# A second feed-forward stage rewritten inside the attention block, with key-stack head columns placed by transfers

### What does this kernel compute?

```python
x = x + xattn0(layernorm(x), ctx)
x = x + ffn0(layernorm(x))
x = x + xattn1(layernorm(x), ctx)
x = x + ffn1(layernorm(x))

def ffn1(x):
    logits = x @ Wg.T                        # 8 experts
    top1 = argmax(logits)
    xhat = (x - mean(x)) * rsqrt(var(x) + 1e-5)
    for e in range(8):
        h = gelu((xhat * ln_scale[e] + ln_bias[e]) @ W1[e] + b1[e])   # 128 -> 32
        y += (top1 == e) * (h @ W2[e] + b2[e])                        # 32 -> 128
    return y
```

### What was edited?

The block of the second feed-forward is gone. Its buffers are allocated in the second attention, its weights are loaded ahead of the stacks, folded at step 0, and its first norms run in the steps after the last batch; its work then follows inside the attention's block, unrolled. Only the norm is transposed into channel-major form, and it serves the logits too. The down products give channel-major output of 512 tokens, which ScalarE copies out of PSUM and TensorE transposes back. The bias rows are three bfloat16 parts. Separately, VectorE writes the head columns of slot 0 only, at step -12, and two transfers copy them to the other slots; and TensorE waits for the attention weights at step -12 instead of before the first idle product. The diff, cut:

```diff
@@ attention, sync
+                    if l == 1:
+                        self.ffn1_load(sp)
...
+                        if g == 0:
+                            sp.wait_ge(s["zeroed"], 3)
+                            for slot in range(1, SLOTS):
+                                sp.dma_start(k_stack[STACK_ROWS:P, :, slot], k_stack[STACK_ROWS:P, :, 0],
+                                             ).then_inc(s["head_cols"], 16)
@@ attention, vector
-                    head_columns(0)
...
-                        if t in (-12, -8):
-                            head_columns(t // 4 + 4)
+                        if l == 1 and t == 0:
+                            self.ffn1_weights_dve(dve, TAIL_BANK)
+                        if l == 1 and t >= B:
+                            if t - B < 2:
+                                first_statistics(t - B)
+                            if t - B >= 1 and t - B < 3:
+                                first_norm(t - B - 1)
+                        if t == -12:
+                            head_columns(0)
+                    if l == 1:
+                        first_statistics(2)
+                        self.ffn1_dve(dve, s["x_add"], A_BANK, P2_BANK, TAIL_BANK)
@@ attention, tensor
-                    pe.wait_ge(s["w_in"], 32 if rope else 16)
                     for t in range(FIRST, B + 4):
+                        if t == -12:
+                            pe.wait_ge(s["w_in"], 32 if rope else 16)
...
+                        if l == 1 and t == 0:
+                            self.ffn1_weights_pe(pe, TAIL_BANK)
...
+                    if l == 1:
+                        self.ffn1_pe(pe, s, B_BANK, A_BANK, P1_BANK, P2_BANK, PV_BANK, TAIL_BANK)
@@ new: one step of each engine
+    def ffn1_act(...):
+        copy_xT(0)
+        for t in range(1, G + 2):
+            if t < G:
+                copy_xT(t)
+            if t >= 2:
+                copy_out(t - 2)
+            if t - 1 < G:
+                copy_mask(t - 1)
+                gelu(t - 1)
+    def ffn1_dve(...):
+        def route(g):
+            nc.vector.tensor_reduce(f.top[:], logit, AX, ALU.max)
+            nc.vector.tensor_tensor(f.eq[:], logit, f.top[:].unsqueeze(2).to_broadcast([P, GB, E1]), ALU.is_equal)
+            nc.vector.tensor_tensor(f.eq[:], f.eq[:], f.rank[:].unsqueeze(1).to_broadcast([P, GB, E1]), ALU.mult)
+            nc.vector.tensor_reduce(f.best[:], f.eq[:], AX, ALU.max)
+            nc.vector.tensor_tensor(f.mask[:], f.rank[:]..., f.best[:]..., ALU.is_equal)   # bf16, 4 copies
...
+        for t in range(1, G + 2):
+            if t >= 2:
+                gated(t - 2)
+            if t - 1 < G:
+                route(t - 1)
+            if t + 2 < G:
+                statistics(t + 2)
+            if t + 1 < G:
+                norm(t + 1)
+            if t >= 2:
+                add_x(t - 2)
+    def ffn1_pe(...):
+        def down(g):
+            nc.tensor.matmul(ps[:, DOWN_BANK], f.b2_rows[:], f.maskT[:], start=True, stop=False)
+            for blk in range(NB1):
+                pe.wait_ge(f.s["hm"], NB1 * g + blk + 1)
+                last = nc.tensor.matmul(ps[:, DOWN_BANK], f.w2[:, blk], f.hm[:, blk], start=False, stop=blk == NB1 - 1)
...
+        def back(g):
+            self.transpose_in(pe, BACK_BANK, f.outT[:]).then_inc(f.s["back"], 1)
...
+        transposes(0)
+        for t in range(1, G + 2):
+            if t < G:
+                transposes(t)
+            if t - 1 < G:
+                logits(t - 1)
+            if t >= 2:
+                down(t - 2)
+            if t - 1 < G:
+                transpose_mask(t - 1)
+                up(t - 1)
+            if t >= 2:
+                back(t - 2)
+            if t - 1 < G:
+                spread(t - 1)
```

More of the change, by code:

```diff
@@ L35 @@
 E1, H1 = 8, 32
+NB1 = E1 * H1 // P
 SLOTS = 3
@@ L69, in wait @@
         eng.wait_ge(sem, value)
[L72 to L85, removed]
+class Stage:
+    pass
 class Kernel:
@@ L105, in renew_semaphores @@
         self.nc.all_engine_barrier()
[L107 to L113, removed]
     def sems(self, prefix, names):
@@ L154, in build @@
             self.attention(1)
-            self.ffn1()
     def consts(self):
@@ L199, in attention @@
             t1_q t2_q rot_q t1_k t2_k rot_k high_q high_k rest_q rest_k mid_q mid_k low_q low_k v_out
-            zeroed head_rows p1 negmax nm_zero split_high split nm_tr nm_out
+            zeroed head_rows head_cols p1 negmax nm_zero split_high split nm_tr nm_out
             p2 exps v_zero v_st pv u_out u_tr den y y_tr yT o_mm x_add routed0 routed""")
@@ L241, in attention @@
             rest = [sb(f"rest_{n}", [P, GT]) for n in "qk"]
+            if l == 1:
+                self.ffn1_buffers(sb)
             w_q, w_qs, w_k, w_ks, w_v, w_o = (self.attn_w[:, n] for n in range(6))
@@ L309, in _ @@
                                 stack(g, w, part)
+                    if l == 1:
+                        self.ffn1_store(sp)
                 @block.gpsimd
@@ L394, in _ @@
                             gather(t + GATHER)
+                        if l == 1 and t == 0:
+                            self.ffn1_weights_pool(pool)
+                    if l == 1:
+                        self.ffn1_pool(pool)
                 @block.scalar
@@ L486, in _ @@
                                           ).then_inc(self.cleared_rows, 16)
+                        if l == 1 and t == 4:
+                            self.ffn1_weights_act(act)
+                    if l == 1:
+                        self.ffn1_act(act, B_BANK, A_BANK, P1_BANK, PV_BANK)
                 @block.vector
@@ L577, in _ @@
                     nc.vector.memset(k_stack[0:STACK_ROWS, :, 0].bitcast(F32), 0.0).then_inc(cleared[0], 1)
-                    head_columns(0)
                     if rope:
                         dve.wait_ge(s["w_in"], 32)
+                    if l == 1:
+                        first_statistics, first_norm = self.ffn1_norms(dve, s["x_add"])
                     for t in range(FIRST, B + 4):
@@ L704, in transpose_u @@
                         pe.wait_ge(s["u_out"], b + 1)
+                        if l == 1 and b == 0:
+                            pe.wait_ge(self.f1.s["bias"], 1)
                         wait(pe, s["x_add"], b)
@@ L731, in _ @@
                             if t == 2:
-                                pe.wait_ge(s["zeroed"], 1 + 2 * SLOTS)
+                                pe.wait_ge(s["zeroed"], 3)
+                                pe.wait_ge(s["head_cols"], 16 * (SLOTS - 1))
                             p2(t - 2, 0)
@@ new lines, in ffn1_buffers @@
+    def ffn1_buffers(self, sb):
+        f = self.f1 = Stage()
+        f.s = self.sems("f1", """w_in ranked expand b2_zero b2_hi b2_rest b2_mid b2_low b2_rows w_folded fold_mm bias
+            stats mv veps rstd xh xh_tr xT logit_mm top eq rank best mask mask_tr maskT up gelu spread hm down outT back out""")
+        f.out_dma = [self.sem(f"f1_out_dma{r}") for r in range(2)]
+        f.w1 = sb("f1_w1", [P, E1, H1])
+        f.w1s = sb("f1_w1s", [P, E1, H1])
+        f.lns = sb("f1_lns", [P, E1])
+        f.lnb = sb("f1_lnb", [P, E1])
+        f.b1 = sb("f1_b1", [P, NB1])
+        f.b1e = sb("f1_b1e", [P, NB1])
+        f.w2 = sb("f1_w2", [P, NB1, P])
+        f.b2 = sb("f1_b2", [E1, P])
+        f.b2_rest = sb("f1_b2_rest", [E1, P])
+        f.b2_parts = sb("f1_b2_parts", [E1, 3, P], BF16)
+        f.b2_rows = sb("f1_b2_rows", [4 * E1, P], BF16)
+        f.wg = sb("f1_wg", [P, E1])
+        f.expand = sb("f1_expand", [E1, NB1 * P])
+        f.expand_rows = sb("f1_expand_rows", [4 * E1, NB1 * P], BF16)
+        f.rank = sb("f1_rank", [P, E1])
+        f.bn = sb("f1_bn", [P, 2, GB, 6])
+        f.mv = sb("f1_mv", [P, 2, GB, 2])
+        f.veps = sb("f1_veps", [P, 2, GB])
+        f.rstd = sb("f1_rstd", [P, 2, GB])
+        f.xh = sb("f1_xh", [P, 2, GT])
+        f.xT = sb("f1_xT", [P, 2, GT])
+        f.top = sb("f1_top", [P, GB])
+        f.eq = sb("f1_eq", [P, GB, E1])
+        f.best = sb("f1_best", [P, GB])
+        f.mask = sb("f1_mask", [P, GB, 4, E1], BF16)
+        f.maskT = sb("f1_maskT", [4 * E1, GT], BF16)
+        f.hg = sb("f1_hg", [P, 2, NB1, GT])
+        f.hm = sb("f1_hm", [P, NB1, GT])
+        f.outT = sb("f1_outT", [P, GT])
@@ new lines, in ffn1_load, with ffn1_store @@
+    def ffn1_load(self, sp):
+        f = self.f1
+        pairs = ((f.w1, "f1_w1"), (f.lns, "f1_lns"), (f.lnb, "f1_lnb"), (f.b1, "f1_b1"), (f.w2, "f1_w2"),
+                 (f.b2, "f1_b2"), (f.wg, "f1_wg"), (f.expand, "f1_expand"))
+        for dst, name in pairs:
+            sp.dma_start(dst[:], self.ins[name]).then_inc(f.s["w_in"], 16)
+    def ffn1_store(self, sp):
+        f = self.f1
+        for g in range(G):
+            sp.wait_ge(f.s["out"], g + 1)
+            sp.dma_start(self.out[:, bass.ts(g, GB)], self.x[:, bass.ts(g, GB)]).then_inc(f.out_dma[g % 2], 16)
+        for r in range(2):
+            sp.wait_ge(f.out_dma[r], 16 * G // 2)
```

(189 more changed lines are left out.)

237 lines of the change are left out of this document (removed).

### What does the profiler show before the change?

One profiled execution on the slowest core, in us unless ns is written; L12 is line 12 of the kernel. 1 busy time (PEld: TensorE's weight loads), 2 busy tenths in 40 slices (PEclk: granted clock), 3 DMA queues, 4 the chain that ended last, 5 costly groups with the idle time before them and its releaser, 6 DMA issues. The chain is left out here.

```text
span 885.9 us, 19721 instructions
## 1 busy us (share of the span) xinstructions
PE 715.5 (81%) x6654; PEld 536.5 (61%) x6678; DVE 569.0 (64%) x1521; ACT 507.2 (57%) x811; POOL 327.3 (37%) x507
## 2 busy tenths in 40 slices
PE   4779999997498910799999995364999999957997
PEld 4546666665386710688888885242666666634664
DVE  6788887774878720355555555646899877646882
ACT  4358888886367900455555554123778888823331
POOL 5565454311836777000000003676666321112220
PEclk9899999999569975799999997766999999977997
DMA  4585665511202411121112102368365564000000
GB/s 155 83 146 114 118 122 101 105 40 28 74 0 82 145 50 53 54 72 49 49 50 67 54 26 81 84 110 129 72 107 107 84 82 50 3 14 12 25 24 37
DMA packets 69248, 63.27 MB, mean 71 GB/s; under 512 B 7938, under 2 KB 60452, under 8 KB 69156
## 3 DMA queue, kind: packets, MB, share of 16 engines
q1 hardware_dynamic: 55716, 48.93, 27.6%
q0 software_dynamic: 4096, 8.40, 3.6%
q10 hardware_dynamic: 9344, 4.72, 1.9%
HBM read 21.16 MB, written 15.66 MB: 42 GB/s over the span
## 5 line engine op out<-in xcount | busy, mean ns | idle before, releaser
L559 DVE TENSOR_REDUCE a_negmax<-psum 128x4 f32<-128x512 f32 x256 | 164.1, 684 | 3.7 <-PE psum L663 2.8
L432 ACT ACTIVATE temp<-psum 128x1024 f32<-128x1024 f32 x128 | 131.1, 1024 | 20.2 <-PE psum L674 11.9
L1216 DVE TENSOR_TENSOR f_h_lo<-psum,f_h_hi 128x512 fp32r<-128x512 f32 x71 | 49.1, 692 | 83.9 <-ACT f_h_hi L1024 83.9
L663 PE MATMUL psum<-a_k_stack,a_q_stack 96*128 96x256 bf16 x512 | 81.8, 278 | 13.8 <-DVE a_negmax L559 13.5
L688 PE MATMUL psum<-temp,a_v_st 128*18 128x128 f32 x2048 | 81.3, 276 | 5.4 <-ACT a_q_stack L447 1.2
L674 PE MATMUL psum<-a_q_stack,a_k_stack 128*128 128x128 bf16 x1024 | 79.5, 221 | 3.5 <-ACT temp L432 2.0
L937 POOL DMA_INDIRECT xs<-scratch,slots x64 | 65.8, 1028 | 35.1 <-issue 35.1
L674 PEld LDWEIGHTS psum<-a_q_stack,a_k_stack 128*128 128x128 bf16 x1024 | 61.0, 98 | 26.3 <-issue 25.9
L688 PEld LDWEIGHTS psum<-temp,a_v_st 128*18 128x18 f32 x2048 | 46.5, 97 | 46.9 <-issue 39.6
L370 POOL CAST a_nm_cols<-a_negmax 128x16 bf16<-128x16 f32 x64 | 13.4, 210 | 164.0 <-DVE a_negmax L559 164.0
L327 POOL DMA_INDIRECT a_yg<-ys,slots x64 | 65.0, 1016 | 16.4 <-issue 15.4
(11 more groups left out here) (220 smaller groups left out, 1782.5 us busy)
## 6 DMA issues: line engine op xcount, KB each, us to landing
a_k_stack<-a_k_parts SPq DMA_DIRECT2D x192, 64.0 KB
a_q_stack<-a_q_parts SPq DMA_DIRECT2D x96, 128.0 KB
xs<-zeros ACTq DMA_DIRECT2D x8, 576.0 KB, 4.6
f_w_in<-in_f_w SPq DMA_DIRECT2D x18, 256.0 KB
scratch<-xs SPq DMA_DIRECT2D x18, 256.0 KB, 3.1
ys<-scratch SPq DMA_DIRECT2D x17, 256.0 KB, 2.4
scratch<-in_ctx SPq DMA_DIRECT2D x16, 256.0 KB, 5.5
x<-in_x SPq DMA_DIRECT2D x8, 256.0 KB, 5.6
```

The costliest lines, as they stand in the source:

```text
L432: nc.scalar.activation(pt[:, unit].rearrange("p a b t -> p (a b t)"), ps[:, P2_BANK:P2_BANK + 2].rearrange("p a n -> p (a n)"), ACT.Exp, s ...
L559: nc.vector.tensor_reduce(negmax[:, b % 2, :, 2 * unit:2 * unit + 2].rearrange("p n b -> p b n"), ps[:, P1_BANK + unit % 2].rearrange("p ( ...
L663: last = nc.tensor.matmul(ps[:, P1_BANK + unit % 2, 2 * j * P:2 * (j + 1) * P], q_cols(b, blk, STACK_ROWS), k_cols(b, blk, STACK_ROWS, sli ...
L1216: nc.vector.tensor_tensor(h_lo[:, n % 2], ps[:, H_BANKS[n % 2]], h_hi[:, n % 2], ALU.subtract,).then_inc(s["bh_lo"], 1)
```

### What were the times without the change?

| what | value |
|---|---|
| median of 3 runs | 887.6 us (886.83 to 900.66) |
| the profiled execution's own time | 887.59 us |
| its span | 885.9 us |
| PE busy | 715.5 us (81%) |
| DVE busy | 569.0 us (64%) |
| ACT busy | 507.2 us (57%) |
| granted TensorE clock, 780 to 800 us | 0.66 |
| granted TensorE clock, 800 to 820 us | 0.74 |
| granted TensorE clock, 820 to 860 us | 1.00 |
| granted TensorE clock, 860 to 886 us | 0.82 |

### Faster or slower?

Change in run time: -4.7%.

The changed kernel took 848.38 us (median of 10 runs, 841.95 to 850.94) against 889.04 us before in the same set (10 runs). The ratio is 0.9532, 95% interval 0.9495 to 0.9570: 4.7% faster. A few executions of a kernel are slow as a whole (900.66 and 903.65 us among those of the kernel before), and ratios leave them out. The profiled execution took 844.43 us with a span of 842.7 us.

| stretch | before | after | saved |
|---|---|---|---|
| start to the first maximum (VectorE, batch 0) | 51.0 | 42.9 | 8.1 |
| first maximum to the last add of the second attention | 732.4 | 736.0 | -3.6 |
| last add to the end of the first spread | 23.9 | 9.0 | 14.9 |
| first spread to the last spread | 67.1 | 47.3 | 19.8 |
| last spread to the span's end | 11.5 | 7.4 | 4.1 |

What follows compares the result with a forecast made beforehand. TensorE was taken to bound the second feed-forward's steady part. Savings of 16 us (groups), 13 (prologue), 3 (tail), 5 and 2 (attention starts), less 1 (folding), sum to 38 off 887.6: 849 us, range 839 to 861.

Steps and rivals of the forecast that it cites:

- TensorE's work per group: Second feed-forward, steady part: TensorE at 7.0 us a group against 9.29; seven groups save 2.3 us each, 16 us.
- Down: Second feed-forward, each group: two 512-column products and one bfloat16 product, estimated at 2.1 us in place of 4.22.
- The clock: Second feed-forward: the lower clock granted all through would double the 7 us a group and end the kernel near 896 us.
- The prologue: Last add to the end of group 0's spread: 23.9 us falls to 11 with norms and weights made ahead, 13 saved.
- The tail: After the last spread of the second feed-forward: about 3 us lost from the time.
- The first attention's start: Head copies and the wait for weights go or move, TensorE's first transposes come some 4 us earlier: 5 us saved.
- The second attention: Second attention: 2 us saved at its start, less 1 us for folding weights at step 0.

### Why was the prediction right?

The forecast was 849 us, from 38 us of saving; 848.38 us was measured, 40.7 us below before. The main cause is the second feed-forward: from the attention's last add to the end it took 63.8 us instead of 102.5. That the total came so near is in part luck: by the two profiles, the four stretches of the start, the prologue, the groups and the tail saved some 10 us more than forecast, and the second attention came out 4.6 us worse.

**TensorE's work per group: right.** A group is four batches, 512 tokens. The sum had 7.0 us for a group in place of 9.29; the trace has 6.82. Down, the products that bring the hidden channels back, was expected at 2.1 us and took 2.23 in place of 4.2, and ScalarE's mask copies left the chain as said. VectorE's 14.14 us busy in 20 are 4.8 us a group, so it stayed under TensorE. Runs confirm that down carries most of it: with down put back into four sets of small products, one for each batch of tokens (token-major), a group at the full clock took 7.73 us, and with the bias in fp32 as well 8.74. That gives back 1.9 of the 2.5 us a group. From the first spread to the last one the change saved 19.8 us where 16 were forecast: seven groups of 2.47 us are 17.3, and 2.0 of the rest are groups of the kernel before that ran longer than 9.29 us, in part at a lower clock (0.74 from 800 to 820 us).

**The clock: named as the danger, but not as a part of the gain.** The prediction named the lower level all through, at 896 us, as the way to a slower kernel. It came for the first group only (0.55 and 0.76 in 780 to 790 us, then 1.00). The token-major kernel with the bias still in bfloat16 shows how near it was: where its clock was 1.00 its groups took only 0.9 us more, 6.4 us over seven, yet its stage took 24 us more (88.1 us, the kernel 864.7), at 0.67 to 0.92 from 800 to 860 us, with TensorE waiting 0.27 us or more for VectorE in each group. Ten idle products in that wait held the clock at 1.00 from 800 to 840 us and at 0.96 from 840 to 860, took 14.7 us off the stage and brought the kernel to 851.7 us. So in this pair the clock was worth more than the shorter products by themselves.

The wait that went with the lower clock seems to come from where that kernel waits: for both blocks of VectorE's product ahead of the bias, while the changed kernel waits for each block behind the bias. By the rows the second block, done at 827.39 us, would have been needed only behind the bias and the first block's product, so that a wait placed as in the changed kernel would probably have cost nothing; this is worked out from the rows and was not run. With the fp32 bias as well the stage took 97.7 us and the kernel 877.1 us, which gives back 34 of the stage's 38.7 us, though norms, routing and overlap stayed new; 13 of the 34 are the longer groups at the full clock, and the rest went with a clock of 0.61 to 0.84.

The Trainium skill (TensorE: Matmul & The Clock Gate, "A second HAM failure mode: psum-queue depth-cycling") reports another kernel in which small idles between groups of products came often enough to make the clock swing between its two levels. The token-major kernel's 0.67 to 0.92 with these waits agree. But the kernel before held 1.00 from 820 to 860 us with a wait of 0.36 us in each of its groups, and the token-major kernel itself held 1.00 from 814 to 836 us with waits of 0.33 us. What else it takes stays open.

**The prologue: right, a little small.** From the last add to the end of the first spread 13 us of saving were expected, 14.9 came (23.9 to 9.0). With norms, weights and folding (scaling the weights by the norm's scale) put behind the attention again it took 15.0 us. So about 6 us are overlap; the other 9 are left to what that run kept, above all one norm for a group instead of two in sequence, which the trace suggests and no run isolated. That run's stage was 9.2 us longer, but the whole took 847.0 us against 848.4 and 843.1: folding inside the attention costs 1.8 us at its first batch (7.22 us to the next one against 5.39), and the rest is not accounted for. What the overlap is worth to the whole is not told from the spread: that run's ratio, 0.9511, lies between the changed kernel's two, 0.9502 and 0.9532.

**The tail: right.** Behind the last spread 3 us were expected to go; 4.1 went (11.5 to 7.4).

**The first attention's start: mis-sized, and half its reason wrong.** 5 us were expected, shared between the head copies and TensorE's earlier start; 8.1 came. TensorE's transposes did start at 9.23 instead of 14.00 us. But with the three copies put back on VectorE and the wait for weights left where the change put it, the transposes still started early, at 11.01 us, and the first maximum was at 51.78 us, no better than the 51.0 of before. So the copies carry all of it: they stand in VectorE's queue ahead of the statistics and the query rotation. The kernel with them took 853.5 us, a ratio of 0.9602 against 0.9502 and 0.9532.

**The second attention:** a gain of 1 us net was expected. The first profile lost 3.6 us between first maximum and last add. But from GpSimd's split of the first batch's maxima in the first attention to that of the last batch's in the second, a second profile of the same kernel took 718.3 us, the first 720.3 and the kernel before 717.5, and three kernels with the same code there 718.9, 723.4 and 726.5. Folding took 1.8 us where it stands; the rest is not told from the spread.

### What carries over to other kernels?

Where a stage is bound by TensorE, count its products per group, turn small fp32 ones into few wide ones or bfloat16 parts, and then place each wait as late as it can stand, so that TensorE doesn't wait for the other engines' part of the same group: in one kernel here a third of a microsecond in each group went with a lower clock that cost more than the products saved, though another kernel kept the full clock with such a wait. Judge a change in a late stage by that stage's own time when the stages ahead of it wander by several microseconds. A fixed pattern needed in several buffers can be made once and copied by transfers when the engine that made it stands on the path to the first real work.

### What did the runs show of the hardware?

Idle products made a kernel faster in mid-stage: ten per group, 0.65 us of extra work, took the kernel from 864.7 to 851.7 us and its stage from 88.1 to 73.4 us, at a granted clock of 1.00 in place of 0.92 from 820 to 840 us. At the lower level of the clock (1.2 against 2.4 GHz) the same products of up took 3.78 us against 1.98. Identical code, from the first batch of the first attention to the last of the second, took 718.3, 718.9, 720.3, 723.4 and 726.5 us in five profiles, with no cause shown here.
